# The 128-column blocks of scores and values: one fp32 product of full copies in place of three split products

## The chip, the cores and the metric

The kernel runs on all 8 cores of one Trainium2 chip, two cores per batch entry, without exchange between cores. The metric is device time in microseconds, that of the slowest core. A profile is one execution, recorded on the slowest core.

## The reference, cut to what matters

Two transformer layers on x of shape (4, 256, 256), in fp32. Layer 0 is attention with 16 heads of 128, causal, followed by a gated network with weights rounded to fp8; layer 1 is an attention with one head of 256 and a second gated network with Hadamard rotations. The change touches layer 0's attention alone:

```python
k = jnp.einsum('ihd,bpd->biph', W_K, x)       # q and v likewise; x is the normalised input
scores = jnp.einsum('biph,biqh->biqp', k, q)
mask = jnp.tril(jnp.ones((pos, pos), dtype=x.dtype))
masked = scores * mask - jnp.float32(10000000000.0) * (1.0 - mask)
attn = jax.nn.softmax(masked / jnp.sqrt(jnp.float32(d_head)), axis=-1)
z = jnp.einsum('biqp,biph->biqh', attn, v)
out = jnp.einsum('df,bqf->bqd', W_O, z_flat)
```

## The kernel before

**Numbers.** TensorE (PE) reads two kinds of 4-byte operand here. F32R is a reduced form; to keep accuracy a value is held as two F32R tensors, a high part (a copy into F32R, made by ACT) and a low part (value minus high part, made by DVE for activations and by GpSimd (POOL) for weights). A product of two such values is three F32R products: high by high, high by low, low by high (`products` at line 374 with `three` at line 379). Elsewhere, in layer 1 and in transposes, PE reads plain F32.

**Tiling.** Tokens are 256, two tiles of 128; heads go in 8 pairs p = 0 to 7, h = 0 or 1 within a pair, and u = 2p + h counts the heads. Per pair, `proj_tile(p, which)` makes q, k and v (which = 0, 1, 2) as one PSUM bank of 512 columns each: for q and k, columns h x 256 + token; for v, columns token tile x 256 + h x 128 + feature. ACT copies the bank into `qkv_hi` (`proj_part`, line 762), DVE subtracts into `qkv_lo` (`proj_part`, line 1015) and counts `proj_split` up. `scores(p, h)` (line 438) multiplies queries of tile 0 with the 128 keys of tile 0 (128 columns), and queries of tile 1 with all 256 keys (256 columns), so the upper half of the causal mask is left out; both go to one bank, in 3 x 128 columns. DVE takes the masked maxima (`maxima`), ACT the exponentials (`exps`), DVE the reciprocals (`sums`), POOL scales the rows (`normalise`), PE turns three 128x128 blocks (`turn`, line 452), ACT and DVE split them into `pt_hi` and `pt_lo` (`pt_part`, lines 793 and 1041). `attend(p, h)` (line 463) multiplies v of key tile 0 with 256 query columns and v of key tile 1 with 128 query columns into z. z is split (`z_part`), and `project` multiplies it with the output weights, two-part too, and adds up over all pairs.

**Order.** Every engine's order is written out by hand; engines are kept in step by counting semaphores only. PE's loop over pairs 1 to 6 (line 530) is scores(p,0), proj(p,2), scores(p,1), attend(p-1,1), proj(p+1,0), turn(p,0), proj(p+1,1), project(p-1), attend(p,0), turn(p,1). `scores(p, h)` waits for q and k of its pair (`proj_split` at 3p+2), `attend` for v and for the split turned probabilities. DVE's loop (line 1117) has, for pairs 2 to 5, steps of rounding layer 0's second weights to fp8 among the rest (`fp8_next`, two instructions per 512 columns, lines 1061 and 1065), and ACT a magnitude for each (`fp8_magnitude`, line 767) into bank_m, which waits for DVE to be done with the one before. In ACT's queue of pair p stand, in this order, pt_part(p,0), proj_part(p+1,0), a magnitude, a copy of weights (`w_hi`), proj_part(p+1,1). DVE's has maxima(p,1), proj_part(p,2), z_part(p-1), fp8, sums(p,1), fp8, pt_part(p,0), proj_part(p+1,0), proj_part(p+1,1).

The lines that use plain F32 products of 128 columns today, which the rows below show, are line 627 (8 records: 4 products), and `gate_up1` at line 709:

```python
mm = nc.tensor.matmul(bank[:, g * P:(g + 1) * P], ug[:, k, c, g, :], xs[:, 1 + k, :],
                      start=k == 0 and g == 0, stop=k == KC - 1 and g == 1)
```

After the eighth pair follow the residual and the second normalisation, then the rest of the program, which the change does not touch but for the name of two buffers that are reused there (`zlast_hi`, `zlast_lo`).

## Time and profile before

| what | us |
|---|---|
| median of 2 runs | 140.23 (139.02 and 141.43) |
| the profiled execution, its own time | 138.85 |
| its span, slowest core | 137.1 |
| spans of the 8 cores | 135.4 to 137.1 |
| PE busy, PE weight loads busy | 127.8, 112.4 |
| ACT, DVE, POOL busy | 91.0, 89.3, 80.7 |

The engine times are of the slowest core. Busy time of PE counts matmuls, whose ends are modelled and which overlap in the pipeline: the time between two starts tells more of a matmul's price than its duration. The same holds, by some 0.1 us, for DVE and ACT, where an instruction's record reaches past the start of the next. A TensorE clock of 1.00 is full speed.

### The profile page before, as it was taken

The page shows a single profiled execution, that of the slowest core. Times are in us where ns is not written, and L with a number is a line of the kernel's source. Part 1 is how long each engine was busy: PE and PEld are TensorE (multiplying, and loading weights), DVE is VectorE, ACT ScalarE, POOL GpSimd, SP SyncE. Part 2 cuts the span into 40 slices and gives each one's busy share as a digit, 9 for nine tenths or more (in the row PEclk, how much of TensorE's full clock was granted, in tenths as well). Part 3 has the DMA queues.
Part 4 walks back from the last instruction along what each step waited for, and adds up shares of the span by engine and source line. Part 5 has one row for each costly group of instructions (what it writes and reads, how often), then busy time and mean ns, then how long its engine had stood idle before and what let it go on. Part 6 is the DMA issues. An engine that isn't in the chain of part 4 may idle for free.

```text
span 137.1 us, 2641 instructions; the slowest of 8 cores (135.4 to 137.1 us)
## 1 busy us (share of the span) xinstructions
PE 127.8 (93%) x910; PEld 112.4 (82%) x910; DVE 89.3 (65%) x273; ACT 91.0 (66%) x226; POOL 80.7 (59%) x89
## 2 busy tenths in 40 slices
PE   5939699999999999999999999989999999899992
PEld 2439698999999999999999988739986886538990
DVE  3721465885877959879777386565739569595741
ACT  3250975899897898978977576664573433788540
POOL 0190895659898778496688983029960787007300
PEclk9986999999999999999999999999999999999999
DMA  3899999950999999950300000000000000000001
GB/s 97 186 230 319 370 308 339 324 216 6 240 282 298 326 311 332 308 206 0 81 0 0 7 2 0 0 0 0 5 0 0 0 0 0 5 0 0 0 0 38
DMA packets 4476, 16.57 MB, mean 121 GB/s; under 512 B 624, under 2 KB 1392, under 8 KB 3824
## 3 DMA queue, kind: packets, MB, share of 16 engines
q1 hardware_dynamic: 4464, 16.41, 39.2%
q8 instruction: 7, 0.11, 0.4%
q14 instruction: 5, 0.04, 0.1%
HBM read 16.28 MB, written 0.13 MB: 120 GB/s over the span
## 4 chain that ended last, share of the span: by engine, by line
PE 74%; DMA 7%; DVE 6%; ACT 3%; issue 3%; POOL 2%; SPq 2%; POOLq 0%; DVEq 0%
PE bank_pj L376 24%; PE bank_o L376 13%; PE bank_s L376 9%; DMA qkv_raw<-in_qkv 7%; PE bank_z L376 6%; PE bank_t L458 4%; PE bank_pj L580 3%; PE bank_pj L709 3%; PE bank_m L376 2%; POOL wqkv_lo L1268 2%; PE bank_z L709 1%; PE bank_m L709 1%; PE bank_pj L659 1%; ACT wqkv_hi L737 1%; ACT qkv_hi L737 1%
## 5 line engine op out<-in xcount | busy, mean ns | idle before, releaser
L1268 POOL TENSOR_TENSOR wqkv_lo<-qkv_raw,wqkv_hi 128x512 fp32r<-128x512 f32 x24 | 30.4, 1290 | 17.3 <-ACT wqkv_hi L737 17.3
L974 DVE TENSOR_TENSOR qkv_lo<-bank_pj,qkv_hi 128x512 fp32r<-128x512 f32 (+1 forms) x25 | 16.5, 665 | 9.5 <-ACT qkv_hi L737 9.5
L376 PE MATMUL bank_pj<-xt_hi,wqkv_hi 128*128 128x256 f32 x64 | 19.0, 307 | 2.2 <-ACT xt_hi L737 2.2
L737 ACT ACTIVATE wqkv_hi<-qkv_raw 128x512 fp32r<-128x512 f32 x24 | 14.3, 623 | 6.8 <-DMA qkv_raw<-in_qkv 6.8
L376 PE MATMUL bank_pj<-xt_lo,wqkv_hi 128*128 128x256 f32 x64 | 18.1, 293 | 0.0
L376 PE MATMUL bank_pj<-xt_hi,wqkv_lo 128*128 128x256 f32 x64 | 18.1, 292 | 0.0
L784 ACT ACTIVATE prob<-prob,nbias 128x128 f32<-128x128 f32 (+1 forms) x32 | 14.2, 447 | 5.5 <-DVE nbias L1031 5.5
L1288 POOL TENSOR_SCALAR probn<-prob,rinv 128x128 f32<-128x128 f32 (+1 forms) x30 | 12.4, 424 | 7.0 <-DVE rinv L1039 6.9
L1031 DVE CUSTOM_DVE_ANT_0 prob<-bank_s,mask_f 128x128 f32<-128x128 f32 (+1 forms) x32 | 10.1, 355 | 8.4 <-PE bank_s L376 8.3
L737 ACT ACTIVATE qkv_hi<-bank_pj 128x512 fp32r<-128x512 f32 (+1 forms) x25 | 14.2, 568 | 1.5 <-PE bank_pj L376 1.5
L376 PEld LDWEIGHTS bank_pj<-xt_hi,wqkv_hi 128*128 128x128 f32 x64 | 12.6, 202 | 2.4 <-ACT wqkv_hi L737 2.4
L376 PEld LDWEIGHTS bank_pj<-xt_lo,wqkv_hi 128*128 128x128 f32 x64 | 12.6, 202 | 0.0
L376 PEld LDWEIGHTS bank_pj<-xt_hi,wqkv_lo 128*128 128x128 f32 x64 | 12.5, 201 | 0.0
L376 PE MATMUL bank_s<-qkv_hi 128*128 128x128 f32 (+1 forms) x32 | 9.5, 297 | 1.1 <-DVE qkv_lo L974 1.1
L1268 POOL TENSOR_TENSOR wo_lo<-wo_raw,wo_hi 128x512 fp32r<-128x512 f32 x8 | 10.4, 1296 | 0.0
L974 DVE TENSOR_TENSOR pt_lo<-bank_t,pt_hi 128x384 fp32r<-128x384 f32 x15 | 8.3, 552 | 2.3 <-ACT pt_hi L737 2.2
L737 ACT ACTIVATE pt_hi<-bank_t 128x384 fp32r<-128x384 f32 x15 | 7.3, 485 | 3.7 <-PE bank_t L458 3.7
L1268 POOL TENSOR_TENSOR wqkv_lo<-wd_a,wqkv_hi 128x512 fp32r<-128x512 f32 x3 | 3.8, 1276 | 9.2 <-ACT wqkv_hi L737 9.2
L376 PE MATMUL bank_s<-qkv_lo,qkv_hi 128*128 128x128 f32 (+1 forms) x32 | 8.9, 279 | 0.0
L376 PE MATMUL bank_s<-qkv_hi,qkv_lo 128*128 128x128 f32 (+1 forms) x32 | 8.9, 278 | 0.0
L376 PE MATMUL bank_pj<-wqkv_hi,xt_hi 128*128 128x256 f32 x28 | 8.0, 285 | 0.2 <-DVE qkv_lo L974 0.2
L376 PE MATMUL bank_o<-wo_hi,z_hi 128*128 128x256 f32 x28 | 8.0, 286 | 0.0
(253 smaller groups left out, 402.9 us busy)
## 6 DMA issues: line engine op xcount, KB each, us to landing
qkv_raw<-in_qkv SPq DMA_DIRECT2D x7, 768.0 KB, 13.7
q_raw<-in_q SPq DMA_DIRECT2D x2, 1152.0 KB, 11.6
wo_raw<-in_wo SPq DMA_DIRECT2D x8, 256.0 KB, 7.7
ug<-in_ug SPq DMA_DIRECT2D x1, 2048.0 KB, 12.2
l1w<-in_l1w SPq DMA_DIRECT2D x1, 1280.0 KB, 12.7
wd_a<-in_wd SPq DMA_DIRECT2D x1, 1024.0 KB, 14.1
qkv_raw<-in_qkv SPq DMA_DIRECT2D x3, 256.0 KB, 4.7
rows<-in_rows SPq DMA_DIRECT2D x1, 512.0 KB, 14.1
```

The lines of the kernel that those rows point to most:

```text
L376: mm = nc.tensor.matmul(dst, lhs, rhs, start=start and n == 0, stop=stop and n == len(pairs) - 1)
L458: mm = nc.tensor.transpose(bank_turn(u)[:, n * P:(n + 1) * P], probn[:, u % 2, n * P:(n + 1) * P], ident[:, :])
L580: mm = nc.tensor.matmul(bank[:, g * SEQ:(g + 1) * SEQ], w[:, k, c, :], x[:, k, :], start=n == 0 and k == 0 and g == 0, stop=n == 1 and k = ...
L659: return nc.tensor.matmul(bank_pj[1][:, t * D:(t + 1) * D], xt[:, k, t * P:(t + 1) * P], wvp[:, k, :], start=t == 0 and k == 0, stop=t == ...
L709: mm = nc.tensor.matmul(bank[:, g * P:(g + 1) * P], ug[:, k, c, g, :], xs[:, 1 + k, :], start=k == 0 and g == 0, stop=k == KC - 1 and g == 1)
L737: return nc.scalar.activation(dst, src, ACT.Copy, **kw)
L784: a = nc.scalar.activation(prob[:, u % 2, cs], prob[:, u % 2, cs], ACT.Exp, bias=nbias[:, u, qt:qt + 1], scale=-1.0, accum_out=rsum[:, u, ...
L974: return nc.vector.tensor_tensor(dst, src, f32(hi), ALU.subtract)
L1031: a = nc.vector.tensor_tensor_reduce(prob[:, u % 2, cs], bank_s[u % 2][:, cs], mask_f[:, (1 - qt) * P:2 * P], -INV_SQRT_DH, 3e38, ALU.add, ...
L1268: return nc.gpsimd.tensor_tensor(dst, src, f32(hi), ALU.subtract)
L1288: a = nc.gpsimd.tensor_scalar(probn[:, u % 2, cs], prob[:, u % 2, cs], rinv[:, u, qt:qt + 1], 1.0, ALU.mult, ALU.mult)
```

## The change

The 128-column products of `scores` and of `attend` are made with plain F32 operands, as one product in place of three. The operands of the 256-column products stay two-part. For this:

- q: tile 0's queries of both heads go as plain F32 into `q_first`, tile 1's as `q_hi` and `q_lo`;
- k: all keys go into `k_hi` and `k_lo`, and tile 0's keys a second time, as plain F32, into `k_first`;
- v: key tile 0 goes into `v_hi` and `v_lo`, key tile 1 as plain F32 into `v_late`;
- turned probabilities: the first two blocks (256 columns) go into `pt_hi` and `pt_lo`, the third into `pt_late`.

The plain copies of q, k and v are made by DVE, each right behind the subtraction of the same bank, and `proj_split` is counted up behind the copy. `pt_late` is copied by ACT behind `pt_hi`, before `t_hi` is counted up.

```diff
@@ -93,12 +93,20 @@
         wqkv_lo = sb("wqkv_lo", [P, 2, 3, KC, 2 * DH], F32R)
         wo_hi = sb("wo_hi", [P, 2, 2, D], F32R)
         wo_lo = sb("wo_lo", [P, 2, 2, D], F32R)
-        qkv_hi = sb("qkv_hi", [P, 2, 3, 512], F32R)
-        qkv_lo = sb("qkv_lo", [P, 2, 3, 512], F32R)
+        q_hi = sb("q_hi", [P, 2, 2, P], F32R)
+        q_lo = sb("q_lo", [P, 2, 2, P], F32R)
+        k_hi = sb("k_hi", [P, 2, 2, SEQ], F32R)
+        k_lo = sb("k_lo", [P, 2, 2, SEQ], F32R)
+        v_hi = sb("v_hi", [P, 2, 2, DH], F32R)
+        v_lo = sb("v_lo", [P, 2, 2, DH], F32R)
+        q_first = sb("q_first", [P, 2, 2, P])
+        k_first = sb("k_first", [P, 2, 2, P])
+        v_late = sb("v_late", [P, 2, 2, DH])
         prob = sb("prob", [P, 2, CAUSAL])
         probn = sb("probn", [P, 2, CAUSAL])
-        pt_hi = sb("pt_hi", [P, 2, CAUSAL], F32R)
-        pt_lo = sb("pt_lo", [P, 2, CAUSAL], F32R)
+        pt_hi = sb("pt_hi", [P, 2, SEQ], F32R)
+        pt_lo = sb("pt_lo", [P, 2, SEQ], F32R)
+        pt_late = sb("pt_late", [P, 2, P])
         z_hi = sb("z_hi", [P, 2, SEQ], F32R)
         z_lo = sb("z_lo", [P, 2, SEQ], F32R)
         q8_raw = sb("q8_raw", [P, PAIRS, Q8_PIECE])
@@ -199,7 +207,7 @@
         def two(ap):
             return ap.rearrange("p (a c) -> p a c", a=2)
 
-        zlast_hi, zlast_lo = (two(w[:, (PAIRS - 2) % 2, 0, :]) for w in (qkv_hi, qkv_lo))
+        zlast_hi, zlast_lo = (w[:, (PAIRS - 2) % 2, :, :] for w in (k_hi, k_lo))
         q8_all = q8[:, :, :].rearrange("p a b -> p (a b)")
         q8_in_row = q8_raw[:, :, :].rearrange("p a b -> p (a b)")
         gate0_w = q8_all[:, 0:KC * I0].rearrange("p (k c m) -> p k c m", k=KC, c=C0)
@@ -441,12 +449,9 @@
                 if u >= 2:
                     pe.wait_ge(max_done, u - 1)
                 bank, slot = bank_s[u % 2], p % 2
-                for qt in range(NT):
-                    q0 = h * SEQ + qt * P
-                    mm = products(bank[:, qt * P:qt * P + (qt + 1) * P], three(
-                        [q[:, slot, 0, q0:q0 + P] for q in (qkv_hi, qkv_lo)],
-                        [k[:, slot, 1, h * SEQ:h * SEQ + (qt + 1) * P] for k in (qkv_hi, qkv_lo)]),
-                        start=qt == 0, stop=qt == NT - 1)
+                nc.tensor.matmul(bank[:, 0:P], q_first[:, slot, h, :], k_first[:, slot, h, :], start=True, stop=False)
+                mm = products(bank[:, P:3 * P], three([q[:, slot, h, :] for q in (q_hi, q_lo)],
+                                                      [k[:, slot, h, :] for k in (k_hi, k_lo)]), start=False)
                 mm.then_inc(s_ready, 1)
 
             def turn(p, h):
@@ -467,12 +472,12 @@
                 if h == 0 and 1 <= p < PAIRS - 1:
                     pe.wait_ge(z_split, p)
                 last = p == PAIRS - 1
-                for kt in range(NT):
-                    ps = slice(0, 2 * P) if kt == 0 else slice(2 * P, 3 * P)
-                    mm = products((bank_zlast[h] if last else bank_z)[:, h * SEQ + kt * P:(h + 1) * SEQ], three(
-                        [v[:, p % 2, 2, kt * SEQ + h * DH:kt * SEQ + (h + 1) * DH] for v in (qkv_hi, qkv_lo)],
-                        [pt[:, u % 2, ps] for pt in (pt_hi, pt_lo)]),
-                        start=(h == 0 or last) and kt == 0, stop=(h == 1 or last) and kt == 1)
+                bank, z0 = (bank_zlast[h] if last else bank_z), h * SEQ
+                products(bank[:, z0:z0 + SEQ], three([v[:, p % 2, h, :] for v in (v_hi, v_lo)],
+                                                     [pt[:, u % 2, :] for pt in (pt_hi, pt_lo)]),
+                         start=h == 0 or last, stop=False)
+                mm = nc.tensor.matmul(bank[:, z0 + P:z0 + SEQ], v_late[:, p % 2, h, :], pt_late[:, u % 2, :],
+                                      start=False, stop=h == 1 or last)
                 if h == 1 or last:
                     mm.then_inc(z_ready, 1)
 
@@ -762,7 +767,14 @@
             def proj_part(p, which):
                 n = 3 * p + which
                 act.wait_ge(proj_ready, n + 1)
-                copy(qkv_hi[:, p % 2, which, :], bank_proj(n)[:, :]).then_inc(proj_hi, 1)
+                bank, slot = two(bank_proj(n)[:, :]), p % 2
+                if which == 0:
+                    a = copy(q_hi[:, slot, :, :], bank[:, :, P:2 * P])
+                elif which == 1:
+                    a = copy(k_hi[:, slot, :, :], bank)
+                else:
+                    a = copy(v_hi[:, slot, :, :], two(bank[:, 0, :]))
+                a.then_inc(proj_hi, 1)
 
             def fp8_magnitude():
                 i = measured[0]
@@ -793,7 +805,8 @@
             def pt_part(p, h):
                 u = 2 * p + h
                 act.wait_ge(t_ready, u + 1)
-                copy(pt_hi[:, u % 2, :], bank_turn(u)[:, 0:CAUSAL]).then_inc(t_hi, 1)
+                copy(pt_hi[:, u % 2, :], bank_turn(u)[:, 0:2 * P])
+                copy(pt_late[:, u % 2, :], bank_turn(u)[:, 2 * P:3 * P]).then_inc(t_hi, 1)
 
             def ug_out(n):
                 act.wait_ge(ug_ready, n + 1)
@@ -1015,7 +1028,17 @@
             def proj_part(p, which):
                 n = 3 * p + which
                 v.wait_ge(proj_hi, n + 1)
-                lo(qkv_lo[:, p % 2, which, :], bank_proj(n)[:, :], qkv_hi[:, p % 2, which, :]).then_inc(proj_split, 1)
+                bank, slot = two(bank_proj(n)[:, :]), p % 2
+                if which == 0:
+                    lo(q_lo[:, slot, :, :], bank[:, :, P:2 * P], q_hi[:, slot, :, :])
+                    a = nc.vector.tensor_copy(q_first[:, slot, :, :], bank[:, :, 0:P])
+                elif which == 1:
+                    lo(k_lo[:, slot, :, :], bank, k_hi[:, slot, :, :])
+                    a = nc.vector.tensor_copy(k_first[:, slot, :, :], bank[:, :, 0:P])
+                else:
+                    lo(v_lo[:, slot, :, :], two(bank[:, 0, :]), v_hi[:, slot, :, :])
+                    a = nc.vector.tensor_copy(v_late[:, slot, :, :], two(bank[:, 1, :]))
+                a.then_inc(proj_split, 1)
 
             def ln_lo(n):
                 for k in range(KC):
@@ -1041,7 +1064,7 @@
             def pt_part(p, h):
                 u = 2 * p + h
                 v.wait_ge(t_hi, u + 1)
-                lo(pt_lo[:, u % 2, :], bank_turn(u)[:, 0:CAUSAL], pt_hi[:, u % 2, :]).then_inc(t_split, 1)
+                lo(pt_lo[:, u % 2, :], bank_turn(u)[:, 0:2 * P], pt_hi[:, u % 2, :]).then_inc(t_split, 1)
 
             def z_part(p):
                 v.wait_ge(zhi_done, p + 1)
```

## Rows read from the trace of the kernel before

**Rows 1.** The page's first part, busy time by engine, in us, share of the span, instructions

```profile
PE 127.8 (93%) x910; PEld 112.4 (82%) x910; DVE 89.3 (65%) x273; ACT 91.0 (66%) x226; POOL 80.7 (59%) x89
```

**Rows 2.** Busy time by stretch: us, then each engine (records), clock, DMA share, GB/s

```profile
14.00:31.98 17.98, 16.61 (x138) 16.00 (x137) 11.92 (x36) 15.05 (x41) 12.91 (x16) 1.00 0.87 291
31.98:68.50 36.52, 36.52 (x315) 36.52 (x314) 28.97 (x79) 32.27 (x82) 28.66 (x35) 1.00 0.73 224
68.50:77.66 9.16, 9.16 (x82) 9.16 (x80) 6.19 (x18) 6.11 (x17) 8.15 (x12) 1.00 0.00 0
```

**Rows 3.** DVE's timeline in pair 3: start us, us, what, idle before

```profile
53.35 0.29 DVE L1031 CUSTOM_DVE_ANT_0 prob<-bank_s,mask_f 128x128 f32<-128x128 f32 x1 [0.26 <-PE bank_s L376]
...
53.57 0.42 DVE L1031 CUSTOM_DVE_ANT_0 prob<-bank_s,mask_f 128x256 f32<-128x256 f32 x1
...
53.91 0.69 DVE L974 TENSOR_TENSOR qkv_lo<-bank_pj,qkv_hi 128x512 fp32r<-128x512 f32 x1
54.62 0.69 DVE L974 TENSOR_TENSOR z_lo<-bank_z,z_hi 128x512 fp32r<-128x512 f32 x1
55.23 0.68 DVE L1061 SCALAR_TENSOR_TENSOR q_raw<-bank_m,q_raw 128x512 f32<-128x512 f32 x1
...
58.42 0.69 DVE L974 TENSOR_TENSOR qkv_lo<-bank_pj,qkv_hi 128x512 fp32r<-128x512 f32 x1 [0.72 <-ACT qkv_hi L737]
```

**Rows 4.** PE's timeline, first score product of pairs 3 and 4

```profile
50.26 0.31 PE L376 MATMUL bank_s<-qkv_hi 128*128 128x128 f32 x1
...
59.39 0.31 PE L376 MATMUL bank_s<-qkv_hi 128*128 128x128 f32 x1
```

**Rows 5.** The timeline at the start, k of pair 0 and its first score product

```profile
15.79 0.69 DVE L974 TENSOR_TENSOR qkv_lo<-bank_pj,qkv_hi 128x512 fp32r<-128x512 f32 x1 [0.31 <-ACT qkv_hi L737]
...
16.53 0.33 PE L376 MATMUL bank_s<-qkv_hi 128*128 128x128 f32 x1 [1.13 <-DVE qkv_lo L974]
```

**Rows 6.** The chain of waits in order of time: start us, us, what

```profile
50.50 0.69 PE bank_s L376 x6
...
53.31 0.64 PE bank_z L376 x6
...
53.96 1.48 PE bank_pj L376 x12
...
129.09 0.36 PE bank_o L376 x3
129.45 0.89 PE bank_m L709 x8
130.34 0.36 PE bank_o L376 x3
```

**Rows 7.** One tile's matmuls, own_ident: duration min/median/max, starts, form

```profile
L376 PE MATMUL bank_m<-own_ident,normed x8: 275/275/275, 107.5 to 108.3; 128*128 128x128 f32 x8
```

**Rows 8.** Groups by form: count, busy us, mean ns, idle before (releaser)

```profile
L1203 DVE COPY qkv_raw<-bank_s 128x256 f32<-128x256 f32 x1 | 0.4, 424 | 0.7 <-PE bank_s L403 0.7
...
L737 ACT ACTIVATE qkv_hi<-bank_pj 128x256 fp32r<-128x256 f32 x2 | 0.8, 384 | 1.0 <-PE bank_pj L376 1.0
...
L737 ACT ACTIVATE wo_hi<-qkv_raw 128x128 fp32r<-128x128 f32 x6 | 1.8, 301 | 0.0
```

**Rows 9.** ACT's timeline in pair 3

```profile
53.99 0.60 ACT L737 ACTIVATE z_hi<-bank_z 128x512 fp32r<-128x512 f32 x1
...
56.76 0.60 ACT L776 ACTIVATE bank_m<-q_raw 128x512 f32<-128x512 f32 x1
...
57.81 0.58 ACT L737 ACTIVATE qkv_hi<-bank_pj 128x512 fp32r<-128x512 f32 x1
```

**Rows 10.** Waits from 14 to 42 us: who for whom, us, times, longest

```profile
PEld bank_t L458 <- POOL probn L1288: 0.3, 1, 0.3
```

**Rows 11.** DVE's timeline in the last pair

```profile
80.54 0.79 DVE L1156 TENSOR_SCALAR probn<-prob,rinv 128x128 f32<-128x128 f32 x2
```

## The prediction, made before the changed kernel was built or run

> **What bounds the kernel now.** I read the page's engine shares first, then busy time by stretch, then the chain of waits in order of time, then the timelines of DVE and ACT in one pair of heads. TensorE (PE) is busy 93% of the span [rows 1]. By stretch, PE is busy for all 36.52 us in which pairs 2 to 5 begin and end (9.13 us a pair), for 9.16 of 9.16 us in pair 6, and short of that by 1.37 us in the start and 0.08 us in the last pair [rows 2]. So in the middle PE's own work is the time. The weight loads (PEld) are busy just as long: 314 loads in 36.52 us, 116 ns each. The other engines have room as a sum (DVE 28.97, ACT 32.27, POOL 28.66 us of 36.52), but they work in a loop with PE, and the reader should look for where the loop has little slack.
>
> That place is the low half of k. In pair 3 DVE writes k of pair 4 at 58.42, takes 0.69 us [rows 3] and ends at 59.11; the scores that read it start at 59.39 [rows 4]. At the start of the kernel the same hand-over is tight: DVE ends at 15.79 + 0.69 = 16.48 and PE starts at 16.53 [rows 5], so a hand-over costs about 0.04 us. The slack in pair 3 is 59.39 - 59.11 - 0.04 = 0.24 us. All other inputs of PE are ready earlier there.
>
> **What PE saves.** A score group and a value group have six products of two-part operands, three with 256 columns and three with 128. Three 256-column ones take 0.36 us; eight records of the single fp32 kind with 128 columns take 0.89 us, 0.111 each; and the two kinds follow one another at 129.09, 129.45 and 130.34 with nothing lost at the switch [rows 6]. A whole fp32 product is two records: the eight of [rows 7] are four products (two chunks by two token tiles, line 627). So it costs 0.22 us. The six now take 0.69 us in scores, and 0.64 us in values with 0.04 more in the first projection after them (1.48 against twelve steps of 0.12) [rows 6], so three 128-column ones cost 0.69 - 0.36 = 0.33 us. The change saves 0.33 - 0.22 = 0.11 us per group, 0.44 us per pair, 32 x 0.11 = 3.5 us in all. The bounds are zero (the new product as dear as the three) and 0.116 (one load of [rows 2] per group); I take 0.11.
>
> The saving lies in the loads: a split product with 128 columns steps at 0.11 us, hardly less than the 0.12 of one with 256, and the loads step at 0.116 [rows 2]. The Trainium skill, "FP8 and Floating Point Precision", section TensorE Precision Notes, has true FP32 take four passes through the array, where the split form here makes three. If time went by passes, the new product would cost four thirds of the three, 0.44 us, and the change would be a loss (rival C). The two records of 111 ns each in [rows 6, 7] may well be two passes each, as an fp32 record of 128 columns takes about what a split one of 256 does, so the rule need not be wrong; it just doesn't set the price of a 128-column product.
>
> **What the other engines get.** DVE's step from one instruction to the next is 0.61 us for 512 columns (54.62 to 55.23) and 0.34 us for 256 (53.57 to 53.91), completion 0.08 later [rows 3]; a copy out of PSUM with 256 columns lasts 424 ns, like the subtractions of that size, so I step it at 0.34 too [rows 8]. q: 0.61 becomes 0.34 + 0.34, +0.07. k: 0.61 + 0.34, +0.34. v: +0.07. Each low half of the turned probabilities goes from 384 to 256 columns: 128 columns at (0.61 - 0.34)/256 per column, -0.13, twice. DVE gets 0.22 us more a pair, out of 9.13 - 7.24 = 1.89 free [rows 2]. ACT: q and v shrink from 512 to 256 columns (0.58 us to 0.38 [rows 8, 9]), -0.2 each; the turned probabilities become 256 + 128 columns, 0.38 and 0.30 overlapping by 0.1 [rows 8], +0.18 each: about nothing. POOL, SP and all DMAs are untouched. No sum binds; orders do.
>
> **The wait that appears.** Follow one period with fp8 work (pairs 2 to 5), T being the start of its scores (50.26 [rows 4]). Today: attend(p-1,1) lets ACT start z_hi at 53.99; DVE does z_lo at 54.62, fp8 at 55.23, a reciprocal and a second fp8 step [rows 3], which frees bank_m for ACT's fp8 at 56.76; behind it in ACT's queue are a weight copy and k_hi (57.81) [rows 9]; then DVE's k_lo at 58.42, T + 8.16. After the change PE reaches z_hi's input 0.33 earlier (three groups: two of scores, one of values), so z_hi could start at T + 3.40 and z_lo at 4.03. But DVE has v_late in front: the second maxima, now at 53.35, start 0.22 earlier (two groups), at T + 2.87, take 0.56 (53.35 to 53.91), then v_lo and v_late 0.68, so z_lo starts at 4.11, only 0.25 earlier than now. All behind moves by this 0.25: k_lo at 7.91, k_first at 8.52, done 0.42 later at 8.94, scores at 8.98. PE alone would be back at 9.13 - 0.44 = 8.69. So PE waits 0.29 us, for k_first, and the pair takes 8.98, a gain of 0.15 instead of 0.44. Behind the waiting scores stand a projection and all else on PE, so all of it counts.
>
> In pair 6 there is no fp8 in ACT's queue ahead of k_hi; k's end comes some 0.4 us ahead of the scores even with k_first, and all 0.44 is kept. Last pair: turn(7,0) follows DVE's normalising, which ends at 80.54 + 0.79 [rows 11] and moves only with the first score group, 0.11; ACT's split copy (+0.18) and the shorter pt_lo (-0.13) cost 0.04 before attend(7,0); the two value groups give 0.22. Sum 0.29.
>
> Start, up to the scores of pair 2: k_first puts the first scores back. q_hi is 0.2 shorter and lets k_hi go earlier, so of 0.34 about 0.15 is left, and the shorter scores return it. Then turn(1,0) waits 0.3 us for POOL's normalising [rows 10], whose chain goes back over the exponentials and pt_lo(0,1) (-0.13): so it comes 0.14 earlier and PE's savings before it turn into wait. attend(1,0) adds 0.11, k(2) with its copy takes 0.05 back: 0.2 us.
>
> **Sum:** 0.2 + 4 x 0.15 + 0.44 + 0.29 = 1.53 us. Behind the attention nothing changes. The profiled execution took 138.85 us (span 137.1), which gives 137.3 us. The median shown, 140.23, is of two runs 2.4 us apart; my sum stands against 138.85 and the lower run, 139.02, so I give 137.4. If the later median is drawn up as the earlier was, it would be near 138.7, inside the range. Own range of this case: four waits of 0 to 0.5 us and 0.08 to 0.116 per group, 136.5 to 138.4.
>
> **Rivals.** (A) *PE stays the bound.* k's chain moves forward with PE, or k_first steps faster than 0.34; for it: DVE has 1.9 us free per pair; against it: the fixed order z_lo, fp8, fp8, ACT fp8, w_hi, k_hi. The gain is 0.25 + 5 x 0.44 + 0.29 = 2.74 us, 136.1 us. (B) *Slower: k_first becomes the bound and its cost is whole.* Place: the last 0.24 us before each pair's scores. The new instructions don't overlap those before them, as v's subtraction now has 0.71 to its successor (53.91 to 54.62 [rows 3]): v costs 0.84 - 0.61 = 0.23 more, k 0.42 more, together 0.65, and the chain does not come forward with PE. From 0.24 on, each further tenth is paid: 0.41 x 4 = 1.64, the start +0.34, less 0.73 from pair 6 and the tail: 140.1 us; with overlap (0.41 - 0.24 = 0.17 a pair) 139.0. For it: the slack is really that small; against it: part of the chain hangs on PE's groups, which shorten. (C) *By passes.* If the new product costs four such steps of 0.111, 0.44 against 0.33, then 32 x 0.11 is lost: 142.4 us. (This is what the rule of the page named above would make of it.) Against it: [rows 6, 7] show 0.22 and 0.33. (D) *The change does nothing for PE:* a switch between the kinds inside one accumulation costs what is saved, although [rows 6] has none between banks. The period is then 9.13 plus at most 0.1: 138.9 to 139.3.
>
> **Chances.** Forecast 0.53, A 0.18, B 0.14, C 0.04, D 0.11. Two per cent of 138.85, about what a measurement of this kernel can tell from no change, is 2.8 us: below 136.1 or above 141.6. Faster: half of A and 0.03 of the forecast, 0.12. Slower: C and 0.01 of B, 0.05. Within: 0.83. The range goes from 135.8, just past A, to 139.8, which takes in D and most of B.
>
> **What would show it.** Right: the scores and value groups with five product steps, two of them fp32 records of about 0.111 us, 0.58 us in the chain where 0.69 stands; PE idle of 0.2 to 0.4 us before the first scores of pairs 3 to 6, released by DVE's copy into k_first; the four periods near 8.98 us, that of pair 6 near 8.7; an unchanged stretch behind 87.7 us, only earlier. Wrong: no such idle and periods of 8.7 (A); periods of 9.2 or more with the same idle, longer (B); new records of over 0.15 us, or more than two of them (C, D).

## The result and the profile after

The changed kernel took 137.92 us in the median of 11 executions (137.08 to 138.76), the kernel before 140.28 (138.86 to 153.08, 10 executions) beside it. The ratio is 0.989, 95% interval 0.984 to 0.994. The forecast was 137.4 us against 138.85, 0.990 (0.989 by its sum of 1.53 us). So the gain is clear of no change, and smaller than the two per cent that the prediction set as the border of faster. Here and below a ratio leaves out, on both sides, executions in which the cores of one die (0 to 3 or 4 to 7) took over 1% longer than the others at a lower clock or the whole was over 1.5% above the fastest, and the table of clocks leaves out only cores at 0.88 or less for an entire execution.

The profiled execution took 138.76 us (span 136.9), only 0.09 less than that of before. That is one core's start and not the change's worth: the other seven cores of this execution have spans of 133.9 to 136.1 us, those of before 135.4 to 137.1. I read it stretch by stretch; the borders are where the chain of waits below enters the first scores of a pair, which is the end of the record before them.

Busy time by stretch, the slowest core (5): us, then each engine (records), clock, DMA share, GB/s. The counterpart is [rows 2].

```profile
33.10:41.84 8.74, 8.74 (x75) 8.51 (x74) 6.56 (x22) 8.12 (x24) 8.19 (x11) 1.00 0.71 206
41.84:50.81 8.97, 8.97 (x74) 8.73 (x75) 7.57 (x24) 7.65 (x23) 6.84 (x9) 1.00 0.99 299
50.81:59.81 9.00, 8.99 (x75) 8.76 (x75) 7.60 (x24) 7.67 (x23) 6.71 (x9) 1.00 1.00 346
59.81:68.81 9.00, 8.99 (x75) 8.76 (x75) 7.59 (x24) 7.68 (x23) 6.71 (x9) 1.00 0.21 65
68.81:77.80 8.99, 8.99 (x77) 8.99 (x77) 6.48 (x21) 5.67 (x18) 8.11 (x12) 1.00 0.01 2
```

Four periods of 8.97 to 9.00 us and one of 8.74 stand where 9.13 and 9.16 stood. In a stretch that begins with the wait for k_first, the wait counts in that stretch; so the short one is the first here, and in the prediction it was the last, pair 6. PE shows as busy through the wait, because its records overlap: the last one before the wait lasts to its end, and the first fp32 record is longer than the others. PEld shows it as idle, 0.23 to 0.24 us just ahead of each border but the last.

The chain of waits on that core: start us, us, what. The counterparts are in [rows 6].

```profile
50.81 0.49 PE bank_s L452 x2
51.30 0.36 PE bank_s L384 x3
51.66 1.44 PE bank_pj L384 x12
53.09 0.22 PE bank_s L452 x2
53.31 0.36 PE bank_s L384 x3
53.68 0.35 PE bank_z L384 x3
54.03 0.22 PE bank_z L479 x2
54.26 1.44 PE bank_pj L384 x12
...
59.81 0.49 PE bank_s L452 x2
```

Here x2 are the two records of an fp32 product, x3 the three split products. A group of scores without a wait is 0.22 + 0.36 = 0.58 us, where 0.69 stood; a value group is 0.58 where 0.64 stood, and the projection behind it takes 1.44 where 1.48 stood. The first pair of records of each period takes 0.49 instead of 0.22: that 0.27 us is the new wait. Its cause is in DVE's timeline and in the waits:

DVE's timeline in the stretch from 50.81: start us, us, what, idle before.

```profile
54.28 0.42 DVE L987 TENSOR_TENSOR v_lo<-bank_pj,v_hi 128x256 fp32r<-128x256 f32 x1
54.61 0.42 DVE L1040 COPY v_late<-bank_pj 128x256 f32<-128x256 f32 x1
54.94 0.68 DVE L987 TENSOR_TENSOR z_lo<-bank_z,z_hi 128x512 fp32r<-128x512 f32 x1
...
58.73 0.69 DVE L987 TENSOR_TENSOR k_lo<-bank_pj,k_hi 128x512 fp32r<-128x512 f32 x1 [0.79 <-ACT k_hi L742]
59.34 0.41 DVE L1037 COPY k_first<-bank_pj 128x256 f32<-128x256 f32 x1
```

The waits from 33 to 82 us: who for whom, us, times, longest.

```profile
PEld bank_s L452 <- DVE k_first L1037: 1.0, 4, 0.2
```

Against T = 50.81, z_lo starts at T + 4.13 (4.11 was predicted), k_lo at 7.92 (7.91), k_first at 8.53 (8.52); it is done at 8.94 (8.94), and the scores start at 9.00 (8.98). The four waits are those ahead of the scores of pairs 3 to 6 (41.84, 50.81, 59.81, 68.81). Counted from pair 2 at 31.98, the stretch from 50.26 that the prediction worked out and called pair 3 is that of pair 4; the four are alike, so no number hangs on it.

The account of the whole span, with the first product of a pair's scores as the border on both sides:

PE's timeline on the slowest core, pairs 2 and 7.

```profile
32.93 0.40 PE L452 MATMUL bank_s<-k_first,q_first 128*128 128x128 f32 x2
77.64 0.39 PE L452 MATMUL bank_s<-k_first,q_first 128*128 128x128 f32 x2
```

DVE's first instruction behind the attention, before and after, on the slowest cores.

```profile
87.71 0.76 DVE L1169 TENSOR_TENSOR xres<-bank_o,xres 128x256 f32<-128x256 f32 x2 [1.36 <-PE bank_o L376]
...
87.58 0.76 DVE L1192 TENSOR_TENSOR xres<-bank_o,xres 128x256 f32<-128x256 f32 x2 [1.31 <-PE bank_o L384]
```

From 31.98 to 77.66 it was 45.68 us [rows 2] and is now 44.71: 0.97 less (1.04 predicted). From there to the end of the attention it was 10.05 and is 9.94: 0.11 less, and 0.13 in the mean of the eight cores, where 0.29 was predicted; behind it nothing changes. Up to pair 2 it was 31.98 and is 32.93: 0.95 more, where 0.2 less was predicted. The eight cores' values for that last border are 30.28 to 31.98 before (median 31.3) and 29.87 to 32.93 after (median 31.1), so the typical start gained 0.2 to 0.3, and cores 5 and 7 (32.93 and 32.11) are the exceptions. What happened to core 5 is in its start:

ACT's and PE's timelines at the start of core 5, then busy time by stretch of core 5 and of core 6.

```profile
13.68 0.63 ACT L742 ACTIVATE wqkv_hi<-qkv_raw 128x512 fp32r<-128x512 f32 x1 [4.12 <-DMA qkv_raw<-in_qkv]
16.69 0.59 PE L452 MATMUL bank_s<-k_first,q_first 128*128 128x128 f32 x2 [2.71 <-DVE k_first L1037]
16.00:20.00 4.00, 3.31 (x16) 3.31 (x17) 2.14 (x12) 2.22 (x9) 3.35 (x3) 0.62 0.98 307
17.00:20.20 3.20, 3.20 (x17) 3.20 (x16) 1.70 (x11) 1.43 (x7) 2.50 (x3) 0.50 0.95 305
16.00:20.00 4.00, 3.87 (x33) 3.66 (x32) 2.81 (x14) 2.62 (x12) 3.21 (x6) 1.00 0.98 312
```

ACT's queue has a weight copy of pair 1 ahead of q_hi. Its DMA landed late on this core, PE stood for 2.71 us, and after that pause the granted clock was 0.50, its lower level (1.2 GHz), from 17.0 to 20.2 us (16 records in 4 us where core 6 has 33). Core 7 had 0.65 in the same stretch. Which core gets this varies from one execution to another, and it isn't owed to the fp32 products: in the trace of before_dummy_copy below, which has none in the attention but has a copy behind k, core 1 has 0.50 from 18.0 to 21.2 us.

### The profile page after: what moved, and what is told of

The parts are those of the page before. It is cut to its first block, busy times and chain, and to the rows that moved or that the text cites. A ratio compares the mean times of both kernels' runs of the same rounds, so it can differ in the third digit from the quotient of the medians.

```text
span 136.9 us, 2617 instructions; the slowest of 8 cores (133.9 to 136.9 us)
## 1 busy us (share of the span) xinstructions
PE 126.1 (92%) x878; PEld 109.4 (80%) x878; DVE 90.7 (66%) x297; ACT 88.8 (65%) x242; POOL 80.6 (59%) x89
## 4 chain that ended last, share of the span: by engine, by line
PE 72%; DVE 8%; DMA 7%; ACT 4%; POOL 2%; SPq 2%; issue 2%; POOLq 0%; DVEq 0%
PE bank_pj L384 23%; PE bank_o L384 13%; DMA qkv_raw<-in_qkv 7%; PE bank_s L384 6%; PE bank_t L463 4%; PE bank_z L384 4%; PE bank_s L452 3%; PE bank_pj L585 3%; PE bank_pj L714 3%; PE bank_m L384 2%; POOL wqkv_lo L1291 2%; PE bank_z L479 2%; PE bank_z L714 1%; PE bank_m L714 1%; PE bank_pj L664 1%
## 5 line engine op out<-in xcount | busy, mean ns | idle before, releaser
L987 DVE TENSOR_TENSOR k_lo<-bank_pj,k_hi 128x512 fp32r<-128x512 f32 (+1 forms) x10 | 6.4, 638 | 5.0 <-ACT k_hi L742 5.0
L452 PE MATMUL bank_s<-k_first,q_first 128*128 128x128 f32 x32 | 7.1, 306 | 2.7 <-DVE k_first L1037 2.7
L742 ACT ACTIVATE pt_hi<-bank_t 128x256 fp32r<-128x256 f32 x15 | 5.7, 378 | 4.0 <-PE bank_t L463 4.0
L452 PEld LDWEIGHTS bank_s<-k_first,q_first 128*128 128x128 f32 x32 | 5.1, 198 | 3.9 <-DVE k_first L1037 3.9
L463 PE MATMUL bank_t<-ident,probn 128*128 128x128 f32 x45 | 7.5, 275 | 0.7 <-DVE probn L1179 0.4
L987 DVE TENSOR_TENSOR pt_lo<-bank_t,pt_hi 128x256 fp32r<-128x256 f32 x15 | 6.3, 420 | 2.7 <-ACT pt_late L742 2.6
L384 PE MATMUL bank_o<-wo_hi,z_lo 128*128 128x256 f32 x28 | 7.9, 283 | 0.0
```

The lines of the kernel that those rows point to most:

```text
L384: mm = nc.tensor.matmul(dst, lhs, rhs, start=start and n == 0, stop=stop and n == len(pairs) - 1)
L452: nc.tensor.matmul(bank[:, 0:P], q_first[:, slot, h, :], k_first[:, slot, h, :], start=True, stop=False)
L463: mm = nc.tensor.transpose(bank_turn(u)[:, n * P:(n + 1) * P], probn[:, u % 2, n * P:(n + 1) * P], ident[:, :])
L742: return nc.scalar.activation(dst, src, ACT.Copy, **kw)
L987: return nc.vector.tensor_tensor(dst, src, f32(hi), ALU.subtract)
```

## The experiments

In all of them "at full clock" means a core with a granted clock of 1.00 in the stretch read. Ratios are to the kernel before, run beside each.

**k_wait_split: take the wait away.** The scores begin with the three 256-column products, and the fp32 product, which alone needs k_first, comes last behind a wait of its own.

```diff
-                nc.tensor.matmul(bank[:, 0:P], q_first[...], k_first[...], start=True, stop=False)
-                mm = products(bank[:, P:3 * P], three(...), start=False)
+                products(bank[:, P:3 * P], three(...), stop=False)
+                pe.wait_ge(k_copied, p + 1)
+                mm = nc.tensor.matmul(bank[:, 0:P], q_first[...], k_first[...], start=False, stop=True)
```

> The changed kernel with the wait taken off the copy: the scores start with the three split products of 256 columns, for which k_lo is enough, and only the fp32 product behind them waits for k_first. Nothing is left out. Theory (the PE idle of 0.26 us before the scores of pairs 3 to 6 is the k_first copy standing behind k_lo): k_lo ends at T + 8.60, the scores can start at T + 8.64, and PE's own work ends at 8.69, so the idle goes, the four periods fall from 9.00 to about 8.70 us, and the first scores of the kernel come 0.34 us earlier. Total about 1.5 us less than the changed kernel: ratio to before 0.978 (the changed kernel had 0.989). Rival 1 (the loop through z_lo, fp8 and ACT sets the period, not the copy): periods stay within 0.05 of 9.00 and the ratio at 0.988. Rival 2 (another input of PE, the turned probabilities or v, is late next): idle appears at another place, periods 8.8 to 8.9, ratio 0.982 to 0.985.

The chain of core 0, where its clock was 1.00:

```profile
60.10 0.36 PE bank_s L385 x3
60.46 0.22 PE bank_s L456 x2
...
68.83 0.36 PE bank_s L385 x3
...
77.55 0.36 PE bank_s L385 x3
```

The wait is gone and the period is 8.73 and 8.72 us, so the step on the wait holds. The time doesn't follow: 138.84 us in the median of 8 executions (138.5 to 139.5), against 139.92 of before (20 executions). By these medians that is 0.992, where 0.978 was expected; for a ratio with its interval too few executions are left. The reason is in the column of the clock (ahead of the DMA share), core 0:

```profile
41.00:50.00 9.00, 9.00 (x73) 9.00 (x72) 7.84 (x24) 7.92 (x23) 7.12 (x9) 0.88 0.98 315
50.00:60.00 10.00, 10.00 (x78) 10.00 (x77) 7.88 (x24) 7.91 (x23) 6.87 (x9) 0.82 0.85 303
60.00:80.00 20.00, 20.00 (x172) 20.00 (x172) 15.24 (x54) 14.72 (x46) 16.74 (x21) 1.00 0.04 15
```

All eight cores have stretches at 0.81 between 19 and 60 us (a row that holds only part of one shows a mean above that), and 1.00 behind them, with PE just as dense. This was expected by no theory, and it became the question of the later runs.

**values_only, scores_only: one half of the change each.** The other half is as before the change.

```diff
values_only, scores():
-                nc.tensor.matmul(bank[:, 0:P], q_first[...], k_first[...], start=True, stop=False)
+                for qt in range(NT):
+                    mm = products(bank[:, qt * P:qt * P + (qt + 1) * P], three(...), start=qt == 0, stop=qt == NT - 1)
scores_only, attend():
-                mm = nc.tensor.matmul(bank[:, z0 + P:z0 + SEQ], v_late[...], pt_late[...], ...)
+                for kt in range(NT):
+                    mm = products((bank_zlast[h] if last else bank_z)[:, h * SEQ + kt * P:(h + 1) * SEQ], three(...), ...)
```

> Only the value products are changed (v_late, pt_late, fp32 product in attend); q, k and the scores as before. Theory: PE saves 0.22 us a pair, and as k has no copy behind it, k_lo ends at about T + 8.82 against a PE period of 8.91: no wait, periods of 8.91 in pairs 2 to 6, and ratio to before about 0.990, as much as the whole change gives. Rival (the gain of the whole is the sum of what the two halves give, each half of it): periods near 9.05, ratio 0.9945.

> Only the scores are changed (q_first, k_first, fp32 product); v, the turned probabilities and attend as before. Theory: PE alone would come to 8.91 us a pair, but k_first is ready at about T + 8.98, so periods of pairs 2 to 5 are 9.00 to 9.03, the same as in the whole change, pair 6 is 8.9, ratio to before 0.992 to 0.994. PE idles about 0.1 us before the scores of pairs 3 to 6. Rival (halves add): periods 9.05 without idle and ratio 0.9945; rival 2 (the wait moves with the copy's cost alone): periods of 9.2 and a ratio over 1.0.

The starts of pairs 3 and 4 in the chain, of values_only and of scores_only:

```profile
50.56 0.69 PE bank_s L382 x6
...
59.50 0.69 PE bank_s L382 x6
```

```profile
50.59 0.36 PE bank_s L450 x2
...
59.65 0.36 PE bank_s L450 x2
```

values_only: period 8.94 (expected 8.91), ratio 0.990 [0.986, 0.995]. No k_first, no wait, and two groups save 0.19 us. scores_only: period 9.06 (expected 9.00 to 9.03), with 0.14 of wait in the 0.36; 138.81 us in one execution, 139.9 to 140.8 in three others, too few for a ratio. The halves don't add up: in the periods with the wait the value half alone gains more than both halves together (0.19 against 0.13 to 0.16), and the score half alone 0.07: the copy that the scores need gives back, as a wait, what their product saves.

**before_dummy_copy: the slack by itself.** The kernel before, with an unused 256-column copy behind k's low half, ahead of the count that PE waits for.

```diff
-                lo(qkv_lo[:, p % 2, which, :], ...).then_inc(proj_split, 1)
+                a = lo(qkv_lo[:, p % 2, which, :], ...)
+                if which == 1:
+                    a = nc.vector.tensor_copy(unused[:, :, :], two(bank_proj(n)[:, :])[:, :, 0:P])
+                a.then_inc(proj_split, 1)
```

> The kernel before with one more DVE copy of 256 columns of k's bank, into a buffer nobody reads, between k_lo and the count that the scores wait for. PE's work is as before. It measures the slack read in the trace. Theory (slack 0.24 us, copy's step 0.34): each period of pairs 2 to 5 gets 0.10 us longer, 9.23 to 9.24, the start 0.34, pair 6 nothing: +0.7 us, ratio 1.005. Rival (no slack: the copy is paid in full in seven pairs): 9.47 a period and ratio 1.015. Rival (copy hidden): 9.13 and 1.000 to 1.002.

```profile
51.35 0.82 PE bank_s L377 x6
...
60.62 0.42 PE bank_s L377 x3
```

Period 9.27, ratio 1.009 [1.005, 1.013]. A step of 0.34 costs 0.14 a period, so the slack was 0.20 (0.24 by the prediction's working), and the copy costs 0.04 a period more than expected.

**after_again: the changed kernel on another chip.**

> The changed kernel once more, beside the two below on one chip, for a like comparison. Expected 0.985 to 0.993 of before, periods of 9.00 us in pairs 2 to 5 with PE idle of 0.26, granted clock 1.00 from 32 to 78 us on every core.

Ratio 0.998 [0.994, 1.002], missed. Busy time by stretch of core 2 in the profiled execution, whose span is 137.7, then of core 0, whose span is 134.4. The borders of core 2's rows are where its clock changes:

```profile
20.80:35.90 15.10, 15.05 (x111) 14.92 (x112) 10.04 (x37) 12.49 (x37) 10.29 (x13) 0.81 0.77 245
36.00:46.40 10.40, 10.40 (x89) 10.20 (x88) 9.01 (x27) 9.00 (x27) 8.90 (x10) 1.00 0.97 287
46.50:61.50 15.00, 15.00 (x115) 15.00 (x114) 11.42 (x33) 12.36 (x33) 10.58 (x13) 0.81 0.83 278
61.60:80.00 18.40, 18.39 (x156) 18.16 (x155) 14.15 (x50) 13.18 (x40) 14.63 (x20) 1.00 0.05 16
...
50.00:60.00 10.00, 10.00 (x84) 9.76 (x84) 8.41 (x26) 8.68 (x28) 7.20 (x9) 1.00 0.77 264
```

The periods of core 0 are 8.99 as ever; core 2 spends 9.87 us on one. Here the change's gain of 1.5 us goes wholly into the clock. The clock falls for neighbouring cores together (0 and 1, 2 and 3, and so on), and for one such couple at other times than for the next. It also comes back by itself: core 2 has 1.00 from 36.0 to 46.4 us, with PE busy all the while and the DMA share at 0.97, higher than in both low stretches (0.77 and 0.83). In the profiled executions of all kernels each low stretch on cores 0 to 3 lasted 15.1 us, and those on cores 4 to 7 lasted 3.5 to 16.7 us.

**split_dummy, start_qk_first, on that chip.** The first gives k_wait_split an unused copy ahead of its late wait, so that PE pauses for about 0.25 us a period again. The second makes ACT do q and k of pair 0 ahead of the weight copies that wait for a DMA.

```diff
split_dummy:
+                    nc.vector.tensor_copy(unused[:, :, :], bank[:, :, 0:P]).then_inc(k_copied, 1)
start_qk_first:
-            w_hi(1, 0)
-            ...
+            proj_part(0, 0)
+            proj_part(0, 1)
+            w_hi(1, 0)
+            w_hi(1, 1)
```

> The kernel with the split wait (scores start with the 256-column products, the fp32 product waits for k_first), but with one more DVE copy of 256 columns, unused, between k_first and the count that the fp32 product waits for. The idle of PE is so put back, 0.2 to 0.3 us a pair, behind the three products instead of in front of them: periods 8.95 to 9.02. Theory (the granted clock of 0.81 to 0.96 from 20 to 60 us in the split-wait kernel comes from PE having no idle on all cores while the other engines and the DMAs are busy too): with the idle back the clock is 1.00 or nearly from 32 to 60 us on all cores, and the ratio to before is 0.987 to 0.992, no slower than the split-wait kernel although its PE waits. Rival (the clock falls for the order of the products or by chance of that chip): clock again 0.81 to 0.95 in the same stretch, and with the added idle the time is 139.5 us or more, ratio over 0.995.

> The changed kernel with another order in ACT's queue at the start: the high halves of pair 0's q and k are made before pair 1's first weights are copied. In the trace of the changed kernel q_hi stands behind that copy, which waits for a DMA until 13.65 us on the slowest core; PE idles 2.7 us before the first scores there and then runs 5 us at a lower granted clock (0.66 to 0.81), which puts this core 1.2 us behind the others. Theory: the first scores come 1 to 2.5 us earlier, the lower clock goes, turn(0,0) then waits for POOL (weights' low parts, until about 19.4 us), so cores that had no low clock gain 0 to 0.3 us and the slowest one 0.7 to 1.5: ratio to before 0.980 to 0.985. Rival (the slowest core is set by late weight DMAs whatever ACT's order is): ratio as the changed kernel's, 0.989, turn(1,0) at the same time on the slowest core.

split_dummy: ratio 0.995 [0.991, 1.000], the same low clocks, period 8.96 to 8.98 at full clock. That is the rival's outcome, with 139.27 us just below what it expected. A short pause in each period does not keep the clock on this chip; nor did the changed kernel's own. At the low clock PE needs longer than the copies, so the pause is gone there. Its chain, core 1 at 0.81:

```profile
50.10 0.27 PE bank_s L457 x2
50.37 1.60 PE bank_pj L386 x12
```

start_qk_first: ratio 1.002 [0.999, 1.005], where 0.980 to 0.985 was expected. On its slowest core, 5, and on core 1, which is 0.2 us shorter, the wait ahead of the first scores is 0.31 us, but POOL's low halves of pair 1's weights are what is late next. The chain of core 1 has

```profile
15.33 3.79 POOL wqkv_lo L1292 x3
19.12 1.24 POOL wo_lo L1292
...
26.80 0.84 POOL probn L1312 x2
```

and pair 2's scores start at 31.8 there, and at 31.4 in the median of the cores, no earlier than the changed kernel's 31.1. In this execution the pause that was taken away had been hidden behind POOL's work.

**after_third, rounded_twice; after_fourth, rounded_twice_again.** The changed kernel beside a version without an fp32 product but with the same steps, on two chips.

```diff
-                nc.tensor.matmul(bank[:, 0:P], q_first[...], k_first[...], start=True, stop=False)
+                for n in range(2):
+                    nc.tensor.matmul(bank[:, 0:P], q_first[...], k_first[...], start=n == 0, stop=False)
```

The copies are of the split products' type, and attend() is changed in the same way. What it leaves out are the low parts of the 128-column blocks, and it counts these blocks twice, so its numbers are others than the changed kernel's.

> The changed kernel once more, beside the next kernel on one chip. It was 0.989 of the kernel before in its first timing and 0.998 on another chip, where the granted clock of cores 2 to 7 fell to 0.81 to 0.93 between 20 and 60 us while cores 0 and 1 kept 1.00. If the chip decides whether the clock falls, the mean granted clock over all cores and executions is near 0.993 with a ratio near 0.989, or near 0.97 with a ratio of 0.995 to 1.003, and nothing between.

> The changed kernel with the copies of the 128-column blocks rounded like the high halves, and their product made twice in place of the one fp32 product (the block counts double, and its low parts are left out). The copies, the waits and the order stay; a product of this kind steps in 0.116 us, so two take 0.23 against 0.22 us, and the period stays 8.98 to 9.00 us at full clock. Theory 1 (the fp32 products draw the clock down): the mean granted clock over all executions goes back to 0.990 or more even where the changed kernel has 0.97, and the ratio to the kernel before is 0.988 to 0.992. Theory 2 (the pace draws it down: TensorE does the same projections in less time): the clock is that of the changed kernel on the same chip within 0.005, and so is the ratio within 0.004.

> The changed kernel a fourth time, beside the next kernel, for the same question: is the mean granted clock near 0.993 with a ratio near 0.990, as in two of its timings, or near 0.97 with a ratio near 0.998, as in one?

> The kernel that makes the products of the 128-column blocks twice from rounded copies (the block counts double, its low parts are left out), once more: in its first timing the clock fell for neither kernel, so the two theories could not be told apart. Where the changed kernel beside it has 0.98 or less: theory 1 (the fp32 products draw the clock down) gives 0.990 here and a ratio of 0.988 to 0.992, theory 2 (the pace does) the changed kernel's own clock within 0.005 and its ratio within 0.004. Where the changed kernel keeps 0.99, nothing is told again.

The changed kernel: 0.990 [0.983, 0.997] and 0.990 [0.986, 0.994]. The doubled split products: 0.992 [0.987, 0.997] and 0.990 [0.987, 0.994]. The clock fell for none of the four, so neither theory was tested. What they tell is the price: one fp32 product of 128 columns costs what two split ones cost. Chain of the first rounded_twice:

```profile
52.90 0.18 PE bank_s L453 x2
53.08 0.41 PE bank_s L384 x3
...
59.62 0.44 PE bank_s L453 x2
```

0.18 + 0.41 = 0.59 for the group against 0.58, and a period of 8.99 (from 50.63 to 59.62 in the same chain).

**rounded_wait_split: no wait and no fp32 product.** The edits of k_wait_split and rounded_twice together; it leaves out the same low parts and counts the same blocks twice.

> The scores that start with the 256-column products (so that the wait for k_first is covered and the period is 8.72 us at full clock), with the 128-column block made twice from rounded copies in place of the one fp32 product (the block counts double, its low parts are left out). No fp32 product is left in the attention. Theory 1 (the fp32 products draw the clock down): the mean granted clock over all cores and executions is 0.985 or more and the time is 0.978 to 0.984 of the kernel before, the gain that the same order with fp32 products did not give. Theory 2 (TensorE without a gap draws it down, whatever the products): 0.96 to 0.975 as there, stretches at 0.81 to 0.95 between 20 and 60 us, and a ratio of 0.99 to 0.997.

Ratio 0.986 [0.979, 0.994], on the chip of after_again. Busy time by stretch of core 0, then of core 2:

```profile
50.00:60.00 10.00, 10.00 (x87) 10.00 (x87) 8.63 (x29) 8.79 (x26) 7.78 (x12) 1.00 0.77 273
...
50.00:60.00 10.00, 10.00 (x78) 10.00 (x77) 7.94 (x25) 7.97 (x23) 7.12 (x9) 0.82 0.66 197
```

Core 0 has periods of 8.70 and a span of 133.1; core 2 does 78 records where core 0 does 87. The mean clock is 0.982, between what the two theories expected (0.985 or more, and 0.96 to 0.975), and the ratio between theirs too.

**The clock over all of these.** Mean granted clock of a core in an execution, and how many are under 0.98, which is where one stretch of 15.1 us at 0.81 puts a core. A1 and A2 are two timings on one chip half an hour apart, B1 and B2 on a second, C is on a third; of the first timing the chip is not known:

| kernel | timing | period at full clock | mean clock | under 0.98 |
|---|---|---|---|---|
| before | A1, A2 | 9.13 | 0.991, 0.992 | 15 of 160, 2 of 110 |
| before | B1, B2 | 9.13 | 0.991, 0.992 | 11 of 232, 9 of 84 |
| before | C | 9.13 | 0.993 | 2 of 120 |
| before_dummy_copy | A1 | 9.27 | 0.992 | 3 of 72 |
| changed, 1st / 4th | first / A2 | 9.00 | 0.993 / 0.993 | 0 of 88 / 2 of 70 |
| changed, 3rd | C | 8.99 | 0.992 | 2 of 50 |
| changed, 2nd | B1 | 8.99 | 0.976 | 60 of 96 |
| scores_only | A1 | 9.06 | 0.985 | 9 of 32 |
| values_only | A1 | 8.94 | 0.986 | 18 of 64 |
| k_wait_split | A1 | 8.72 | 0.967 | 54 of 64 |
| split_dummy | B1 | 8.97 | 0.975 | 75 of 104 |
| start_qk_first | B1 | 8.99 | 0.970 | 85 of 100 |
| rounded_twice | C / A2 | 8.99 | 0.991 / 0.993 | 4 of 86 / 0 of 48 |
| rounded_wait_split | B2 | 8.70 | 0.982 | 20 of 48 |

Within A1 a shorter period goes with more low clocks: 3 of 72 at 9.27 us, 15 of 160 at 9.13, 9 of 32 at 9.06, 18 of 64 at 8.94 (28% like the one before), 54 of 64 at 8.72. But half an hour later on the same chip (A2) the changed kernel, at 8.99, has 2 of 70, and the kernel before 2 of 110 instead of 15 of 160. So the period alone doesn't decide, and a difference between timings needn't be one between chips. On chip B rounded_wait_split, denser and without an fp32 product, has 20 of 48 against the changed kernel's 60 of 96. That hints at the fp32 products, but it is another timing, and the numbers that TensorE multiplies are others too, so it isn't shown. What is shown is that the clock can fall with no fp32 product in the attention, that one and the same kernel keeps it in three timings and loses it in a fourth, and that it comes back with TensorE and the transfers as busy as before. The cause is open: where the changed kernel loses the clock, no kernel without its fp32 products was timed beside it.

## Why the prediction was right, and where it missed

**The price of an fp32 product.** Predicted 0.22 us, as two records of 0.111. Measured 0.22 in the chain, and the same time with two split products in its place (rounded_twice). Rival C, the time by passes, is out: four product steps would be 0.44. The Trainium skill's four passes of a true FP32 product ("FP8 and Floating Point Precision", TensorE Precision Notes) are not contradicted; two records of 0.11, each for twice the passes of a split one, would look like this.

**The saving per group.** Predicted 0.11, 0.44 a pair; measured a tenth less. Without a wait the period is 8.72 or 8.73 (k_wait_split): 0.40 to 0.41 a pair, 0.10 a group. The scores save 0.11 (0.69 to 0.58), the values 0.19 a pair (9.13 to 8.94 in values_only), 0.095 a group. Rival D, nothing for PE, is out by the same rows.

**The wait that appears.** This step decided between the forecast and rival A, and it held: each position of DVE's chain within 0.02 us, the wait 0.27 for 0.29, the periods 8.97 to 9.00 for 8.98. k_wait_split removes the wait with one order changed and the period goes to rival A's size, so it was this wait and no other. B's place was right and its price wrong: the new copies do step at 0.33 us (54.28, 54.61, 54.94), overlapping those before them.

**Pair 6.** The 0.44 was kept, as 0.41: one period of 8.74 among those of 9.00. Together with the four others this is 0.97 for 1.04.

**The start.** Predicted 0.2 less; 0.2 to 0.3 by the medians of the cores, 0.95 more on the slowest one. From a core's first scores to its scores of pair 2 it was 15.44 to 15.47 us on all eight cores and is 15.00 to 15.02 on the six with no low clock there: 0.44 less, where the prediction's steps have 0.35. Ahead of that the first scores start 0.18 later in the median, where it has 0.15. So the sizes are about right, but the first part lies within the spread of the cores (14.84 to 16.53 before). I took the start for fixed by the order of instructions, and it depends on when a DMA lands and on the clock after the pause: the cores differ by 3 us at pair 2's scores, twice the whole gain. start_qk_first, which removes the pause, gained nothing.

**The last pair.** Predicted 0.29, measured 0.11 to 0.13. The step that failed is that turn(7,0) moves with the scores: it was to come 0.11 earlier, and comes 0.05 later. The rest held nearly: from the end of DVE's normalising to the end of the attention it was 6.38 us and is 6.22, so 0.16 for the 0.18 expected (0.22 for the two value groups less 0.04). DVE's timeline, and POOL's, before (the DVE row is [rows 11]) and after:

```profile
78.57 2.41 POOL L1300 TENSOR_TENSOR wd_b<-wd_a 128x1024 f32<-128x1024 f32 x1
```

```profile
78.61 2.40 POOL L1323 TENSOR_TENSOR wd_b<-wd_a 128x1024 f32<-128x1024 f32 x1
80.32 1.04 DVE L1179 TENSOR_SCALAR probn<-prob,rinv 128x128 f32<-128x128 f32 x2
```

DVE now starts normalising 0.22 earlier (80.32 for 80.54) and takes 0.25 longer (1.04 for 0.79), so it ends at 81.36 as against 81.33. Counted from the first scores of pair 7 that is 3.72 us instead of 3.67. Both times the end is 0.35 us behind the end of POOL's instruction (81.01 and 80.98). It is so in every kept trace: on all eight cores of all fourteen runs the two DVE instructions end 0.34 to 0.35 us behind POOL's, though they start about 0.45 us ahead of that end in the kernel before, 0.55 in scores_only, 0.59 in values_only, 0.69 in the changed kernel and up to 0.76 in rounded_wait_split, and the earlier they start the longer they take. So these two DVE instructions wait for POOL's 2.4 us step, and turn(7,0) hangs on POOL. The Trainium skill has a reason ("SBUF — State Buffer", section SBUF: two separate sides): DVE and GpSimd share a port pair as an exclusive lock, and whichever of a GpSimd instruction and a DVE instruction in a two-port mode starts first has it for its whole length, while the other blocks. The constant 0.35 agrees; no row says in which mode DVE ran, and no run here took POOL's step away.

**The sum.** 1.53 us predicted. The mean span of a core, executions with held cores aside, is 136.4 to 136.6 in the five later timings of the kernel before and 135.1 in the first timing of the changed one, so 1.4 measured. The parts in the profiled executions add up to about the same: 0.97 in the middle, 0.13 at the end, 0.25 at the start by the medians. The ratio came out within 0.001, which is partly luck: the end and the middle were 0.16 and 0.07 too large, the start 0.05 too small. It also holds only where the clock does: the same kernel gave 0.989, 0.990, 0.990 and, on chip B, 0.998. The prediction took [rows 2]'s clock of 1.00 as given and had no case in which the change itself lowers it. That case was inside the range, though for no reason that the prediction names. Two slips of its text change nothing: the 0.08 us in which PE isn't busy in the last pair stand in no row of [rows 2], and rival B with overlap adds up to 139.1 us and not 139.0.

Not tried: letting DVE copy k_first while ACT reads the same bank for k_hi, which would take the copy off the path without a new order on PE.

## What to carry to other kernels

Trading three weight-bound products for one that costs two steps saves a step of the loads, but the full-precision copy that it needs must have a place to go: read the slack at the hand-over (here 0.2 us) before counting the saving, and let the product that needs the late operand come last in its accumulation (here 8.72 us a period instead of 9.00 at full clock, though the clock took most of that back). Do the half of a change whose copies have slack first; here the values alone gave 0.990, as much as all of it. When the bound is a dense TensorE on all eight cores, read the granted clock by stretch and by core, on more than one chip and beside the kernel before each time, before calling a missing gain a lost one.

## What the runs showed of the hardware

Under load the granted clock fell to 0.81 of full speed on two neighbouring cores at a time (in the second timing of the changed kernel, 2 and 3 had 0.81 from 50 to 60 us while 0 and 1 kept 1.00). On core 2 there it was 0.81 for 15.1 us, 1.00 for 10.6, 0.81 for 15.1 and 1.00 again; PE was busy for 40.45 of the 40.50 us in the first three rows shown above, and the DMA share was 0.77, 0.97, 0.83 and only then 0.05. So neither a long pause of TensorE nor the end of the transfers brought it back at 36 us. No low stretch starts behind 54.1 us in any profiled execution, and the transfers end soon behind that, so that they have a part in the fall isn't excluded. The Trainium skill ("TensorE: Matmul & The Clock Gate", Part 1) has a limiter of the peak current that takes a whole die to 13/16, 0.81, once three of its cores run dense matmuls, as long as the load lasts. The level agrees; here it took two cores rather than the die, in some timings and not in others, and let go while TensorE was as dense as before.

At 0.81 twelve split products of 256 columns take 1.60 us instead of 1.44 (the rows of split_dummy), 11% more, and an fp32 product pair of 128 columns 0.27 instead of 0.22, near the whole 1/0.81. Why the wide product loses only half of what the clock does was not looked into.
